# Experts split four to three between VectorE and ScalarE in the last five groups, and GpSimd normalising half of the first six

## The diff under test

For groups 0 to 5 GpSimd normalises tiles 2 and 3 of the group, after the four-element product that makes their offset; ScalarE goes on normalising tiles 0 and 1, and all four tiles from group 6 on. For groups 11 to 15 the first of the two banks holds four experts and the second three. VectorE weighs four there and ScalarE three; GpSimd adds one column block to the first of three in the pair sum where it added two blocks to two. The last pair sum, on VectorE, is cut in the same way. Counts that others wait on follow.

```diff
@@ -57,6 +57,8 @@
     BASE = E - 1
     DV, AV = BASE // 2, BASE - BASE // 2
     LN_EXP_SET, SIGMOID_SET = 6, 2
+    EARLY = 6
+    LATE = 11
 
 
     NU = 2 * RAD + BH
@@ -304,6 +306,7 @@
         nmr2 = sem("nmr2")
         nmean_ready = sem("nmean_ready")
         xc2_ready = sem("xc2_ready")
+        xc2_pool = sem("xc2_pool")
         t2_done = sem("t2_done")
         xTh_ready = sem("xTh_ready")
         xTl_ready = sem("xTl_ready")
@@ -431,6 +434,18 @@
             t, rest = divmod(u + ahead, QUARTERS)
             return [divmod(t, R)] if rest == 0 and 0 <= t < Q * R else []
 
+        def vector_experts(n):
+
+            return DV + (n >= LATE)
+
+        def dve_parts(tiles):
+
+            return DV * tiles + max(tiles - LATE * R, 0)
+
+        def scalar_halves(groups):
+
+            return 2 * groups - min(max(groups, 0), EARLY)
+
         def issued(n, ahead, other):
 
             return min(max(n + -((ahead - other) // (R * QUARTERS)), 0), Q)
@@ -624,8 +639,17 @@
             def mean_root(n):
                 g.wait_ge(rstd2, n + 1)
                 g.wait_ge(nmean_ready, n + 1)
-                wait_from_one(g, xc2_ready, 2 * (n - 1))
+                wait_from_one(g, xc2_ready, scalar_halves(n - 1))
                 g.tensor_tensor(nmr[:, n % 2, 0:R], nmean[:, n % 2], rstd[:, n % 4, 0:R], ALU.mult).then_inc(nmr2, 1)
+
+            def pool_norm(n):
+                if n < EARLY:
+                    g.wait_ge(nmr2, n + 1)
+                    wait_from_one(g, t2_done, n - 1)
+                    for r in range(R // 2, R):
+                        ins = g.tensor_scalar(xc[:, n % 2, r, 0:C - 1], x1[:, n, r, 0:C - 1], rstd[:, n % 4, r:r + 1],
+                                              nmr[:, n % 2, r:r + 1], ALU.mult, ALU.add)
+                    ins.then_inc(xc2_pool, 1)
 
             def share_sum(n):
 
@@ -653,7 +677,7 @@
             def spread_sum(n):
                 g.wait_ge(wt_ready, 2 * n + 2)
 
-                wait_from_one(g, dve_part, (n - TD + 1) * R * DV)
+                wait_from_one(g, dve_part, dve_parts((n - TD + 1) * R))
                 wait_from_one(g, act_part, (n - TD + 1) * R)
                 g.tensor_tensor(wsel[:, n % TD], wt1[:, :, :], wt2[:, :, :], ALU.add).then_inc(w_ready, 1)
 
@@ -667,7 +691,9 @@
 
                 g.wait_ge(act_part, n * R + r + 2)
                 two = ys[:, r:r + 2]
-                g.tensor_tensor(two[:, :, 0:2 * C], two[:, :, 0:2 * C], two[:, :, 2 * C:4 * C], ALU.add).then_inc(sum_a, 1)
+                pairs = BASE - vector_experts(n) - 2
+                g.tensor_tensor(two[:, :, 0:pairs * C], two[:, :, 0:pairs * C], two[:, :, 2 * C:(2 + pairs) * C],
+                                ALU.add).then_inc(sum_a, 1)
 
             def sum_tiles(n, r):
                 g.wait_ge(sum_a, (n * R + r) // 2 + 1)
@@ -679,12 +705,12 @@
             def final(n):
                 if n < Q - 1:
                     g.wait_ge(sum_b, (n + 1) * R // 2)
-                    g.wait_ge(dve_part, (n + 1) * R * DV)
+                    g.wait_ge(dve_part, dve_parts((n + 1) * R))
                     g.tensor_tensor(outs[:, n % OD], acc[:, n % OD], ysum, ALU.add).then_inc(out_ready, 1)
 
             def first_half_final():
                 g.wait_ge(sum_b, Q * R // 2 - 1)
-                g.wait_ge(dve_part, (Q * R - R // 2) * DV)
+                g.wait_ge(dve_part, dve_parts(Q * R - R // 2))
                 half = slice(0, R // 2)
                 g.tensor_tensor(outs[:, (Q - 1) % OD, half], acc[:, (Q - 1) % OD, half], ysum[:, half],
                                 ALU.add).then_inc(out_ready, 1)
@@ -715,7 +741,7 @@
             g.wait_ge(h_ready, (BATCHES - 1) * BATCH)
             g.memset(xc[:, :, :, C - 1:C], 1.0).then_inc(ones_ready, 1)
 
-            pieces = ((minus_mean, MINUS), (mean_root, MEAN_ROOT), (share_sum, SHARE_SUM), (residual, RESIDUAL), (fix_corner, FIX), (spread, SPREAD), (spread_sum, SPREAD_SUM),
+            pieces = ((minus_mean, MINUS), (mean_root, MEAN_ROOT), (pool_norm, NORM_A), (share_sum, SHARE_SUM), (residual, RESIDUAL), (fix_corner, FIX), (spread, SPREAD), (spread_sum, SPREAD_SUM),
                       (final, FINAL))
             for u in TURNS:
                 for n, r in due_tile(u, SUM_PAIRS):
@@ -883,8 +909,8 @@
 
                     wait_from_one(a, sum_b, ((n - 1) * R + r) // 2 + 1)
                 ins = a.activation(ys[:, r, e * C:(e + 1) * C], PY[2 * (r % 2) + 1][:, e * C:(e + 1) * C],
-                                   ACT.Copy, scale=wsel[:, n % TD, r, DV + e:DV + e + 1])
-                if e == AV - 1:
+                                   ACT.Copy, scale=wsel[:, n % TD, r, vector_experts(n) + e:vector_experts(n) + e + 1])
+                if e == BASE - vector_experts(n) - 1:
                     ins.then_inc(act_part, 1)
 
             def log_var(n):
@@ -908,7 +934,8 @@
                 normalise(n, 0, R // 2)
 
             def second_norm(n):
-                normalise(n, R // 2, R)
+                if n >= EARLY:
+                    normalise(n, R // 2, R)
 
             def gap_exp(n):
                 a.wait_ge(gap_ready, n + 1)
@@ -920,7 +947,8 @@
             for u in TURNS:
                 for e in range(AV):
                     for n, r in due_tile(u, -e):
-                        weigh(n, r, e)
+                        if e < BASE - vector_experts(n):
+                            weigh(n, r, e)
                 for piece, n in due(pieces, u):
                     piece(n)
 
@@ -1265,7 +1293,7 @@
                     v.wait_ge(w_ready, n + 1)
                     v.wait_ge(acc_init, n + 1)
                 else:
-                    v.wait_ge(dve_part, (n * R + r) * DV + e)
+                    v.wait_ge(dve_part, dve_parts(n * R + r) + e)
                 v.scalar_tensor_tensor(out=acc[:, n % OD, r], in0=PY[2 * (r % 2)][:, e * C:(e + 1) * C],
                                        scalar=wsel[:, n % TD, r, e:e + 1], in1=acc[:, n % OD, r],
                                        op0=ALU.mult, op1=ALU.add).then_inc(dve_part, 1)
@@ -1285,22 +1313,22 @@
                       (second_share, SHARE_B), (start_sum, START_SUM))
             for u in TURNS:
 
-                for e in range(DV):
+                for e in range(DV + 1):
                     for n, r in due_tile(u, -e):
-                        weigh(n, r, e)
+                        if e < vector_experts(n):
+                            weigh(n, r, e)
                 for piece, n in due(pieces, u):
                     piece(n)
 
             half = slice(R // 2, R)
             two = ys[:, half]
             v.wait_ge(act_part, Q * R)
-            v.tensor_tensor(two[:, :, 0:2 * C], two[:, :, 0:2 * C], two[:, :, 2 * C:4 * C], ALU.add)\
-             .then_inc(last_pairs, 1)
+            v.tensor_tensor(two[:, :, 0:C], two[:, :, 0:C], two[:, :, 2 * C:3 * C], ALU.add).then_inc(last_pairs, 1)
             v.wait_ge(last_pairs, 1)
             v.wait_ge(out_ready, Q - 1)
             v.tensor_tensor(ysum[:, half], two[:, :, 0:C], two[:, :, C:2 * C], ALU.add).then_inc(last_tiles, 1)
             v.wait_ge(last_tiles, 1)
-            v.wait_ge(dve_part, Q * R * DV)
+            v.wait_ge(dve_part, dve_parts(Q * R))
             v.tensor_tensor(outs[:, (Q - 1) % OD, half], acc[:, (Q - 1) % OD, half], ysum[:, half],
                             ALU.add).then_inc(last_out, 1)
 
@@ -1396,7 +1424,8 @@
                 ins.then_inc(wout_done, 1)
 
             def turn_x(n):
-                p.wait_ge(xc2_ready, 2 * n + 2)
+                p.wait_ge(xc2_ready, scalar_halves(n + 1))
+                p.wait_ge(xc2_pool, min(n + 1, EARLY))
                 if n < 2:
                     p.wait_ge(ones_ready, 1)
                 wait_from_one(p, xTl_ready, n)
@@ -1426,21 +1455,22 @@
                     ins = p.matmul(PW[:, r], lo, weh[:, BASE], start=False, stop=True)
                 ins.then_inc(base_done, 1)
 
-            wh, wl = [[w[:, e0:e1].rearrange("p e c -> p (e c)") for e0, e1 in ((0, DV), (DV, BASE))]
-                      for w in (weh, wel)]
+            def columns(w, e0, e1):
+
+                return w[:, e0:e1].rearrange("p e c -> p (e c)")
 
             def experts(n, r):
 
                 tile = n * R + r
                 if tile >= 2:
                     p.wait_ge(act_part, tile - 1)
-                    p.wait_ge(dve_part, (tile - 1) * DV)
+                    p.wait_ge(dve_part, dve_parts(tile - 1))
                 hi, lo = xTh[:, n % TD, r], xTl[:, n % TD, r]
-                for s in range(2):
-                    bank = PY[2 * (r % 2) + s][:, 0:(DV, AV)[s] * C]
-                    p.matmul(bank, hi, wh[s], start=True, stop=False)
-                    p.matmul(bank, hi, wl[s], start=False, stop=False)
-                    ins = p.matmul(bank, lo, wh[s], start=False, stop=True)
+                for s, (e0, e1) in enumerate(((0, vector_experts(n)), (vector_experts(n), BASE))):
```

(4 more changed lines are left out.)

## The program it belongs to

```python
# h: the result of the first layer (layer norm, three 7x7 circular convolutions
# with gates, an eight-step scan)
x = x + h @ W_out + b_out
t = x.reshape(4, 128 * 128, 128)
z = (t - mean(t, -1)) / sqrt(var(t, -1) + 1e-5)
p = softmax(z @ router_w + router_b)                # 8 experts
top_p, top_i = top_k(p, 2)
top_p = top_p / sum(top_p)
y_e = z @ expert_w[e] + expert_b[e]                 # for each of the 8 experts
out = t + top_p[0] * y_{top_i[0]} + top_p[1] * y_{top_i[1]}
```

## The kernel as it stood

| | before |
|---|---|
| time, median of 3 runs | 270.92 us (270.01 to 270.93) |
| profiled execution: its time, its span | 270.48 us, 268.9 us |
| TensorE busy in the span | 214.5 us (80%) |
| VectorE busy | 218.2 us (81%) |
| ScalarE busy | 203.3 us (76%) |
| GpSimd busy | 169.6 us (63%) |
| GpSimd, one scale-and-shift of a 128x128 tile (L556, first layer) | 840 ns |

### Its profile

How to read it: one execution, slowest core, us unless ns; L and a number is a source line. 1 busy time by engine, 2 the same in 40 slices (tenths; PEclk the granted TensorE clock), 3 DMA queues, 4 the chain that set the end, 5 groups by cost and what they waited for, 6 DMA issues and landing times.

```text
span 268.9 us, 8140 instructions; the slowest of 8 cores (267.1 to 268.9 us)
## 1 busy us (share of the span) xinstructions
PE 214.5 (80%) x1970; PEld 149.2 (55%) x1970; DVE 218.2 (81%) x901; ACT 203.3 (76%) x543; POOL 169.6 (63%) x364
## 2 busy tenths in 40 slices
PE   0006466777999999999789999999999998777891
PEld 0002122336999999766776667676667554333440
DVE  2798999985736663856789999999999998999775
ACT  2199989763366969566879989999989988765672
POOL 8943113529999453501134777978878977877883
PEclk9999777979999999999999999999999999999997
DMA  6935611399577772198000001111101111110112
GB/s 134 288 111 171 169 28 28 35 197 207 139 196 201 194 206 87 24 280 324 1 2 2 24 20 41 40 45 40 38 4 43 41 41 41 39 43 1 41 41 78
DMA packets 16626, 24.80 MB, mean 92 GB/s; under 512 B 7301, under 2 KB 8003, under 8 KB 16579
## 3 DMA queue, kind: packets, MB, share of 16 engines
q1 hardware_dynamic: 16579, 24.28, 33.2%
HBM read 19.52 MB, written 4.75 MB: 90 GB/s over the span
## 4 chain that ended last, share of the span: by engine, by line
PE 55%; DVE 23%; issue 14%; DMA 2%; ACT 2%; DVEq 1%; POOL 1%; SPq 0%; ACTq 0%; POOLq 0%
PE PS L1367 17%; PE PS L1441 7%; PE PS L1443 6%; PE PS L1442 6%; DVE stats L1034 5%; DVE work L1269 5%; PE PS L1395 4%; PE PS L1451 3%; DMA hs<-xb 2%; PE PS L1377 2%; PE PS L1404 2%; DVE XN L1083 1%; DVE stats L1198 1%; PE PS L1424 1%; PE PS L1425 1%
## 5 line engine op out<-in xcount | busy, mean ns | idle before, releaser
L885 ACT ACTIVATE work<-PS,wsel 128x128 f32<-128x128 f32 x256 | 79.4, 386 | 13.7 <-PE PS L1443 13.3
L1269 DVE SCALAR_TENSOR_TENSOR work<-PS,wsel,work 128x128 f32<-128x128 f32 x192 | 65.4, 341 | 8.3 <-PE PS L1443 2.2
L1441 PE MATMUL PS<-weh,XN 128*128 128x384 f16 (+1 forms) x128 | 44.9, 351 | 10.1 <-DVE work L1269 5.1
L1367 PE MATMUL PS<-toep,XN 128*128 128x112 f16 x768 | 47.0, 224 | 1.6 <-DVE XN L1083 1.6
L1367 PEld LDWEIGHTS PS<-toep,XN 128*128 128x128 f16 x768 | 46.8, 98 | 1.9 <-issue 1.9
L1443 PE MATMUL PS<-weh,XN 128*128 128x384 f16 (+1 forms) x128 | 45.0, 352 | 0.0
L1442 PE MATMUL PS<-wel,XN 128*128 128x384 f16 (+1 forms) x128 | 45.0, 351 | 0.0
L670 POOL TENSOR_TENSOR work<-work 128x512 f32<-128x512 f32 x31 | 39.5, 1273 | 3.3 <-ACT work L885 3.3
L903 ACT ACTIVATE work<-XN,nmr,rstd 128x127 f32<-128x127 f32 x64 | 28.9, 530 | 0.0
L1333 PE MATMUL PS<-XN,perm 128*128 128x512 f16 x36 | 17.9, 497 | 13.4 <-DVE XN L1078 8.3
L1441 PEld LDWEIGHTS PS<-weh,XN 128*128 128x128 f16 x128 | 12.4, 97 | 28.5 <-issue 23.8
(11 more groups left out here) (158 smaller groups left out, 541.8 us busy)
## 6 DMA issues: line engine op xcount, KB each, us to landing
toep<-tap_table SPq DMA_DIRECT2D x64, 135.6 KB, 3.4
hs<-xb SPq DMA_DIRECT2D x9, 512.0 KB, 6.4
XN<-xt SPq DMA_DIRECT2D x8, 512.0 KB, 10.0
y<-work SPq DMA_DIRECT2D x15, 256.0 KB, 2.0
tap_table<-work SPq DMA_DIRECT2D x32, 17.0 KB, 2.6
raw<-expert_w SPq DMA_DIRECT2D x1, 512.0 KB
wlast<-expert_w SPq DMA_DIRECT2D x1, 448.0 KB
hs<-xb SPq DMA_DIRECT2D x1, 320.0 KB, 3.4
```

The source lines that it names most:

```text
L885: ins = a.activation(ys[:, r, e * C:(e + 1) * C], PY[2 * (r % 2) + 1][:, e * C:(e + 1) * C], ACT.Copy, scale=wsel[:, n % TD, r, DV + e:DV ...
L1269: v.scalar_tensor_tensor(out=acc[:, n % OD, r], in0=PY[2 * (r % 2)][:, e * C:(e + 1) * C], scalar=wsel[:, n % TD, r, e:e + 1], in1=acc[:, ...
L1367: ins = p.matmul(into[:, :, :, lo:hi], XN[:, c, xl, s * WB:s * WB + NBLK], taps[:, :, :, u:u + hi - lo, wl], start=t == 0, stop=t == len(t ...
L1441: p.matmul(bank, hi, wh[s], start=True, stop=False)
```

## Timing with the edit

The kernel now needs 1.4% more time.

The changed kernel takes 274.70 us, median of 4 runs (273.99 to 275.33), against 270.71 us before; the ratio is 1.0144 with a 95% interval of 1.0115 to 1.0172, which is 3.9 us.

What follows compares the result with a forecast made beforehand. VectorE was taken to set the late pace. From 270.9 us, the late stage adds 5.5 us and the early part takes off 0.5, giving 275.9 us, in 8 of 10 cases between 272.3 and 279.0 us.

Steps and rivals of the forecast that it cites:

- What bounds the late groups: Groups 11 to 15, about 227 to 264 us: VectorE sets the pace, busy 7.00 and 7.16 us of 8.
- The load on VectorE: Groups 11 to 15: 20 weighings moved from ScalarE add 6.9 us, or 8.5 us with their share of pauses.
- What ScalarE's relief gives back: Late stage: part of TensorE's 3.2 us of waits ended by ScalarE, and of VectorE's matmul waits, returns: 2.5 us.
- The early part: Groups 0 to 5: GpSimd does 12 normalisations alongside, ScalarE loses 5.8 us; only first groups' wait shortens, gain 0.5 us.
- The tail: End of the kernel: the last pair sum, half as wide, was left out of the sum, with no size given.
- The other side: Bank-pair handover sets late pace; VectorE absorbs weighing, 3.2 us back, ramp 1 us: about 268 us; faster by >0.5%: 0.13.

## Review

### Why the prediction was right, and which terms were off

**What bounds the late groups.** The prediction said that VectorE sets the pace in groups 11 to 15 and that moving twenty weighings to it must cost time. That was right, and it is the main cause of the slowdown: with the extra weighings alone, ScalarE, GpSimd and the bank split left as they were, the kernel took 274.50 us, 1.0154 times before (1.0123 to 1.0185), where the whole change gave 1.0144. In the late stage of the changed kernel (last transposition to last weighing) TensorE's waits for VectorE rose from 4.8 to 11.2 us, ScalarE stood idle for matmuls for 19.1 us in place of 9.5, and VectorE waited for none, where it had waited 1.5 us.

**The load on VectorE** was mis-sized. Twenty weighings were counted at 0.346 to 0.43 us each, 6.9 to 8.5 us; the forecast of 5.5 us for the stage, with 2.5 us taken off, uses 8.0 of it. With the extra weighings alone the late stage grew by 4.05 us, 0.20 us net for each. An engine at 7.0 to 7.2 us of 8 had been read as nearly full; it was less full than its busy time says, in part because busy time counts an instruction that stands still. On core 7 of the changed kernel, VectorE's stage holds 6.9 us (20 x 0.346) more of weighings but only 4.5 us more of busy time, as these two windows over the stage show (after the stretch and its length come the busy times of PE, PEld, DVE, ACT and POOL). Before:

```profile
205.20:264.60 59.40, 48.93 (x366) 26.90 (x365) 52.59 (x244) 45.65 (x160) 48.23 (x73) 1.00 0.10 38
```

After:

```profile
203.50:266.70 63.20, 49.31 (x367) 26.97 (x365) 57.13 (x264) 40.80 (x140) 43.78 (x73) 1.00 0.10 37
```

Of the 2.4 us that disappeared, 1.5 us are found in one small operation, the difference of the two largest logits. It works on 128x4 elements and takes 134 ns at the least and 156 ns in the median, but 0.96, 0.72 and 0.96 us in its last three calls of the kernel before. VectorE, before:

```profile
231.54 0.96 DVE L1236 TENSOR_TENSOR gap<-mx 128x4 f32<-128x4 f32 x1
```

GpSimd, before:

```profile
231.22 1.26 POOL L683 TENSOR_TENSOR work<-work 128x512 f32<-128x512 f32 x1 [0.20 <-DVE work L1269]
```

VectorE's operation ends at 232.50 us, when GpSimd's sum ends (232.48 us); the two others end within 0.03 us of one too. In the changed kernel the three take 0.88, 0.15 and 0.15 us. The first still ends with such a sum; VectorE comes to the two others when GpSimd is in none. GpSimd and VectorE, after:

```profile
237.57 1.26 POOL L709 TENSOR_TENSOR work<-work 128x512 f32<-128x512 f32 x1 [0.20 <-POOL work L703]
```

```profile
239.01 0.15 DVE L1264 TENSOR_TENSOR gap<-mx 128x4 f32<-128x4 f32 x1
```

The remaining 0.9 us is a matter of how busy time is counted: the record of an instruction overlaps that of the next by some 0.06 us, which counts once in busy time, and 20 more instructions make 1.2 us more of such overlap (66.0 us of durations in 52.6 busy before, 71.7 in 57.1 after), while all other operations took 0.2 us longer.

The idle time of the stage shrank by a further 0.7 us (6.81 to 6.07). So 6.9 - 2.4 - 0.7 = 3.8 us, which is this core's growth. Within that idle time VectorE's waits for matmuls (1.5 us) went and its other idle stretches over 0.15 us shrank by 0.4 us, but the short pauses grew by 1.2 us (3.9 to 5.1). The prediction was right that a weighing brings its pause with it. What it had too large is the price, as pause and overlap cancel and leave 0.35 us a weighing, 7 us for twenty; and 3.3 us came back, where it counted 2.5: the matmul waits, the 1.5 us of standing still, and the 0.4 us. That standing still was in no term of the sum.

The Trainium skill, "SBUF — State Buffer", section "Who interferes with whom", says that a VectorE instruction with two SBUF inputs contends with a GpSimd instruction that reads SBUF, while one with at most one SBUF input and outside the two-port performance modes does not, and that the loser blocks until the other ends. The traces here agree: the 128x4 difference of two SBUF tiles took 0.96 us and ended with GpSimd's sum, and the weighing took at most 360 ns with its tile in PSUM but up to 1329 ns with both tiles in SBUF.

**What ScalarE's relief gives back** was counted, with what VectorE waits less, at 2.5 us of the late stage. Alone it gives nearly that: with one expert less on ScalarE and three left on VectorE the kernel took 268.29 us, 0.9918 times before, 2.05 us less in the stage and 0.65 us in the tail. Up to 0.9 us of the 2.05 may be owed to GpSimd's shorter sums, as the 128x4 difference took 0.96, 0.33 and 0.42 us there. Beside four weighings on VectorE it gives little: the stage is 62.80 us with the relief, narrower sums and the banks at 4 and 3 experts, and 63.20 without, the tail 0.90 and 1.10, 0.6 us together. The term was taken as one that adds to the other; but once VectorE ends nearly every wait, an earlier ScalarE starts nothing. Measured one by one, both terms were too large, 8.0 us against 4.05 and, in the stage, 2.5 against 0.4, and the two errors partly cancel: 5.5 us was forecast for the stage and 3.65 measured. The early part was 0.8 us worse than counted and the tail 0.6 us better; so that the forecast of 275.9 us came out only 1.2 us above the measured 274.7 is in part luck, as errors of up to 4 us stood against one another.

**The early part** was counted as a gain of 0.5 us and lost 0.3. The step that failed is that GpSimd does the normalisations alongside at no cost. Its queue also holds a 0.2 us correction of `hT` that the next projection matmul waits for, and the change put the two normalisations ahead of it. In the kernel before, on core 7, the correction follows the copy of `hT` directly. ScalarE's copy and GpSimd's correction:

```profile
124.22 0.69 ACT L863 ACTIVATE hT<-PS,eps_h 128x512 f32<-128x512 f32 x1
```

```profile
125.06 0.21 POOL L641 TENSOR_TENSOR hT<-hT,fac 128x4 f32<-128x4 f32 x1 [0.36 <-ACT hT L863]
```

In the changed kernel, where this stage comes 2.0 us earlier on this core, the copy, and then GpSimd's queue:

```profile
122.25 0.69 ACT L889 ACTIVATE hT<-PS,eps_h 128x512 f32<-128x512 f32 x1
```

```profile
122.91 0.92 POOL L650 TENSOR_SCALAR work<-XN,rstd,nmr 128x127 f32<-128x127 f32 x2 [0.18 <-POOL nmr L643]
123.79 0.20 POOL L665 TENSOR_TENSOR hT<-hT,fac 128x4 f32<-128x4 f32 x1
```

TensorE's projection then waits 0.34 us for the correction:

```profile
124.24 0.38 PE L1421 MATMUL PS<-brow,ones 128*128 128x512 bf16 x1 [0.34 <-POOL hT L665]
```

Up to 145 us the projections of this core waited so three times, 1.2 us in all; before, and with the correction ahead of the normalisations, none did.

From the copy's start to the correction's it is 0.84 us before and 1.54 us after. With the early part alone and the correction put ahead of the normalisations, the first expert matmul came 28.5 us after the last convolution matmul, against 29.4 us with the early part alone in the change's order and 29.1 us before. So the gain that the prediction expected was there, about 0.7 us at that point and some 0.45 us by the last transposition, and the order in the queue spent it. The normalisations themselves were cheaper than the bound taken from the first layer: 0.46 us a tile, not 0.84. That 0.84 us is a mean, too: nine of the twelve operations behind it took 0.57 us and three 1.64 to 1.66.

**The tail**, left out of the sum, gave 0.6 us: the last pair sum, half as wide, took 0.43 us on core 7 where it had taken 0.98. In the run with the extra weighings alone, where it kept its width, it took 0.68 us and the tail 1.12 us (unrounded), against 1.46 before and 0.86 in the change, so more than half of the gain does not come from the width. Before, the pair sum, which reads two SBUF tiles, started at 264.58 us while GpSimd was in its last sum (264.29 to 265.01 us); with the extra weighings no GpSimd operation ran beside it. That this is why it was longer is likely but was not tested by itself.

**The other side.** The way to 268 us, in which VectorE takes the fourth weighing into its pauses, is ruled out by the run with the extra weighings alone, 4.2 us slower. Its own terms do not give 268 either: 3.2 us and 1 us off 270.9 are 266.7. That the cost lies in VectorE's queue is read from the traces: VectorE waits for no matmul in the late stage of the changed kernel, and its idle time there shrank by 0.7 us only, beside 6.9 us of added work. An extra operation on VectorE that no bank waited for also made the kernel slower (280.93 us), but its twenty calls took 14.0 us in place of 6.9, so this run does not separate the queue from the handover by its time. A weighing of the usual length off the handover was not run.

### What to carry to other kernels

When two engines end the waits of a third in turn, the relief of one and the load on the other are not terms to be added: price the load on the engine that will end the waits, and count the relief only up to where that engine takes over. Before work is placed on an engine that looks idle, read what stands behind it in that engine's queue, and put the short operation that another engine waits for ahead of the long one. Busy time holds stalls: an operation that is several times longer than its own minimum says that the engine has room its busy share hides, and what ends together with it names who holds it.

### What the runs showed of the hardware that was not expected

A small VectorE operation with both inputs in SBUF stretches from 0.13 us to 0.96 us while GpSimd is in a sum over SBUF tiles, and ends within 0.03 us of it; with one input in PSUM, 192 weighings beside the same sums took 307 to 360 ns. Of 20 weighings whose tile was taken from SBUF in place of PSUM, nine took 350 to 379 ns and nine 893 to 1329 ns, each of the latter beside GpSimd operations for at least 745 ns; these 20 made the late stage 9.8 us longer where 20 from PSUM made it 4.05 us longer.
